# Large attention with a reordered front and side work at named key tiles, experts as 128-row chunks with a spreading product

**Profile.** The page is one execution under the profiler, slowest core; times in us unless marked ns, Lnnn a source line. Parts: engine busy times, 40 slices in busy tenths (PEclk is TensorE's granted clock), DMA queues, the critical chain, the costliest instruction groups (busy, mean ns, idle before and its releaser), DMA issues. The chain is left out here.

```text
span 3132.8 us, 50156 instructions
## 1 busy us (share of the span) xinstructions
PE 2743.6 (88%) x17688; PEld 1779.7 (57%) x17688; DVE 1573.3 (50%) x2714; ACT 1269.2 (41%) x2578; POOL 1234.1 (39%) x656
## 2 busy tenths in 40 slices
PE   6878345599999999999999999999969899999998
PEld 4656224464556455545554655465426577777776
DVE  4756676246445644654465446544529633333332
ACT  4557122134433544444445444544425433333332
POOL 1011000347667766776677657766740000000000
PEclk9989656689999999999999999999979999999999
DMA  1000300111110110111111011101030000000000
GB/s 44 1 16 0 131 0 0 62 42 40 43 38 27 53 42 27 38 53 38 31 38 53 30 39 38 53 27 43 16 161 0 1 1 0 0 0 0 0 0 27
DMA packets 26585, 98.12 MB, mean 31 GB/s; under 512 B 3808, under 2 KB 8544, under 8 KB 25120
## 3 DMA queue, kind: packets, MB, share of 16 engines
q1 hardware_dynamic: 24864, 94.15, 9.1%
q10 hardware_dynamic: 1664, 3.18, 0.3%
HBM read 55.71 MB, written 2.10 MB: 18 GB/s over the span
## 5 line engine op out<-in xcount | busy, mean ns | idle before, releaser
L755 POOL TENSOR_TENSOR cx_acc<-cx_acc,cx_prob 128x1024 f32<-128x1024 f32 (+1 forms) x352 | 835.1, 2373 | 396.6 <-ACT cx_prob L1043 389.2
L1043 ACT ACTIVATE cx_prob<-cx_st 128x512 f32<-128x512 f32 (+1 forms) x832 | 477.5, 596 | 539.4 <-PE cx_st L883 518.1
L1140 DVE TENSOR_REDUCE cx_mhalf<-cx_mx 128x1 f32<-128x804 f32 x512 | 485.7, 987 | 217.8 <-PE cx_mx L859 217.7
L894 PE MATMUL cx_av<-cx_prob,cx_kv 128*64 128x512 f32 (+1 forms) x1664 | 453.6, 624 | 0.0
L882 PE MATMUL cx_st<-cx_q,cx_k 128*128 128x512 f32 (+1 forms) x832 | 368.0, 442 | 42.6 <-ACT cx_prob L1043 42.0
L1606 PE MATMUL moe_gu<-moe_wgu,moe_xnT 128*128 128x352 f32 x1280 | 398.1, 462 | 0.0
L859 PE MATMUL cx_mx<-cx_kp,cx_q 128*128 128x402 f32 x1024 | 303.0, 379 | 62.5 <-DVE cx_mhalf L1140 59.2
L883 PE MATMUL cx_st<-cx_q,cx_k 128*128 128x512 f32 (+1 forms) x832 | 332.8, 400 | 0.0
L859 PEld LDWEIGHTS cx_mx<-cx_kp,cx_q 128*128 128x128 f32 x1024 | 174.1, 193 | 248.2 <-DVE cx_mhalf L1140 186.7
L1606 PEld LDWEIGHTS moe_gu<-moe_wgu,moe_xnT 128*128 128x128 f32 x1280 | 241.8, 191 | 124.4 <-issue 6.7
L1741 DVE SCALAR_TENSOR_TENSOR moe_hid<-moe_silu,moe_coef,moe_gu 128x176 f32<-128x176 f32 x320 | 126.9, 397 | 350.9 <-ACT moe_silu L1669 349.0
(11 more groups left out here) (210 smaller groups left out, 3667.9 us busy)
## 6 DMA issues: line engine op xcount, KB each, us to landing
cx_k<-cx_kp SPq DMA_DIRECT2D x32, 804.0 KB, 3.9
cx_ctx<-in_cx_ctxN SPq DMA_DIRECT2D x32, 416.0 KB, 3.2
cx_ctxr<-in_cx_ctxrN SPq DMA_DIRECT2D x32, 416.0 KB, 4.1
cx_k<-cx_kp SPq DMA_DIRECT2D x32, 402.0 KB, 5.2
moe_wgu<-in_moe_wgu SPq DMA_DIRECT2D x5, 1408.0 KB, 13.6
moe_wd<-in_moe_wd SPq DMA_DIRECT2D x4, 896.0 KB, 24.8
x_all<-in_x SPq DMA_DIRECT2D x1, 2048.0 KB, 4.0
cx_wq<-in_cx_wq SPq DMA_DIRECT2D x1, 2048.0 KB, 12.0
```

Of the source, the lines that this page charges most:

```text
L755: pool.tensor_tensor(acc[rows, :, :], sofar, prob[slot(kt)][rows, :, :], ALU.add).then_inc(s_acc, 1)
L894: last = pe.matmul(av[DCX * p:DCX * p + DCX, :], kv[e][0:nk(kt), kt, :], prob[slot(kt)][0:nk(kt), p, :], start=(kt == 0), stop=(kt == NKT ...
L1043: act.activation(prob[slot(kt)][rows, p, :], st[p][rows, :], ACT.Exp).then_inc(s_exp, 1)
L1140: dve.tensor_reduce(mhalf[:, i // 2, i % 2:i % 2 + 1], mx[i % 2][:, :, 0:KQ], AX.XY, ALU.max)\
```

**Old kernel.**

| what | us |
|---|---|
| median of 3 runs | 3134.79 (3134.65 to 3139.06) |
| the profiled execution, its time | 3134.59 |
| its span | 3132.8 |
| mean granted clock of TensorE | 0.942 |
| PE busy | 2743.6 (88%) |
| DVE busy | 1573.3 (50%) |
| ACT busy | 1269.2 (41%) |
| POOL busy | 1234.1 (39%) |

**Reference program.**

```python
# L1_xattn: 16 heads, queries of 192 with rotary tables, keys and values from kv_c [1601, 64]
q_hk = (hidden_q @ Wq.T).reshape(Bv, Sv, H, K)
q_big = jnp.einsum('bshk,hkq->bshq', q_hk, w_kc_q)
q_big = _apply_rope(q_big, sin_q[None, :, None, :], cos_q[None, :, None, :])
kv_r = _apply_rope(kv_c, sin_k[None], cos_k[None])
q_r = jnp.einsum('bshq,hqr->bhsr', q_big, W_qr)
k_r = jnp.einsum('bld,hdr->bhlr', kv_r, W_kr)
attn = jax.nn.softmax(jnp.einsum('bhsr,bhlr->bhsl', q_r, k_r), axis=-1)
ctx_c = jnp.einsum('bhsl,bld->bhsd', attn, kv_r)
ctx_lat = jnp.einsum('bhsd,hkd->bhsk', ctx_c, w_kc_kv)
out = ctx_lat.transpose(0, 2, 1, 3).reshape(Bv, Sv, H * K) @ Wo.T
...
# L1_ffn: every expert is computed for every row, coef is 0 where it is not chosen
shared = _silu_and_mul(x @ shared_gate_up_w.T) @ shared_down_w.T
shared = shared * jax.nn.sigmoid(x @ sgate_w.T)
routing_weights = jax.nn.softmax((x @ gate_w.T).astype(jnp.float32), axis=-1)
topk_w, topk_ids = jax.lax.top_k(routing_weights, 4)
coef = jnp.sum(jnp.where(topk_ids == e, topk_w, 0.0), axis=-1)
acc = acc + (_silu_and_mul(x @ w13_e.T) @ w2_e.T) * coef[:, None]
```

**Patch.** In the large attention the rotary tables are loaded together with the layer's weights, earlier. In front of the first batch the queries are made ahead of the keys, whose turning lies between the query products; the second batch's keys are turned between the maxima of the first; GpSimd's padding comes behind the first keys. Within the batches the side work gets other key tiles (a table of the number of maxima pieces per key tile, and lists for the query copies), the query copies are cut from two to four parts, and the copy of the odd batch's queries goes from ScalarE to VectorE. In absorb_weights the products of one shape stand next to each other.

The experts are computed transposed: a chunk is 128 of the 3584 (padded) hidden columns on the partitions by 512 rows of x, in 4 groups of rows and 28 chunks. The transposes of the hidden values and their copies are gone. Each row's 17 coefficients, split into three bf16 parts, are turned once a group, and one bf16 product a chunk spreads them over the chunk's 128 partitions by an owner table; VectorE multiplies silu by that and then by the up values. The loop is unrolled, and each group's rows are stored when they are done.

```diff
+    tables = (sb("cx_tab", [P, 2, 3, S]), sb("cx_kcos", [P, NKT, DCX]), sb("cx_ksin", [P, NKT, DCX]))
     shapes = {"wq": [P, CH, D], "wkcq": [P, CH, CQ], "wqrT": [DCX, CH, 2, CQ], "wkrT": [DCX, CH, DCX],
               "wkckv": [P, CH, DCX], "woT": [P, CH, D]}
     raw = {key: prep_sb(f"cx_{key}", shape) for key, shape in shapes.items()}
-    return kept, raw, [(raw[key][tuple(slice(None) for _ in shape)], a[f"cx_{key}"])
-                       for key, shape in shapes.items()]
+    pairs = [(raw[key][tuple(slice(None) for _ in shape)], a[f"cx_{key}"]) for key, shape in shapes.items()]
+    pairs += [(tables[0][:, :, :, :], a["cx_tab"]), (tables[1][:, :, :], a["cx_kcos"]), (tables[2][:, :, :], a["cx_ksin"])]
+    return kept, tables, raw, pairs
...
-            for cs in range(2):
-                for e, tile, rows, cols in ((0, 0, slice(0, P), slice(0, P)), (0, 1, slice(0, 64), slice(P, CQ)),
-                                            (1, 1, slice(64, P), slice(P, CQ)), (1, 2, slice(0, P), slice(0, P))):
+            wide = [(0, 0, slice(0, P), slice(0, P)), (1, 2, slice(0, P), slice(0, P))]
+            narrow = [(0, 1, slice(0, 64), slice(P, CQ)), (1, 1, slice(64, P), slice(P, CQ))]
+            for pieces in (wide, narrow) if j % 2 == 0 else (narrow, wide):
+                for cs, (e, tile, rows, cols) in product(range(2), pieces):
...
-    HEADS_AT = 2
+    HEADS_AT = 1
+    KEEP_AT = (0, 1, 2, 4)
+    ODD_AT = (0, 1)
+    KV_AT = 3
     OUT_AT = 5
     SUM_AT = 4
     KH_AT = 6
@@ -656,11 +656,14 @@
     NEGATE_AT = 9
     ROWS_AT = 11
 
+    PIECES_AT = ((0, 0, 1, 3, 3, 5, 4), (0, 0, 0, 0, 0, 3, 3, 3, 3, 4))
+
     def pieces(e, kt, third):
 
-        start, end = (9, 3 * NEGATE_AT + 3) if e else (4, 3 * QUERIES_AT)
-        first = lambda k: min(max(0, -(-(k - start) * PIECES // (end - start))), PIECES)
-        return range(first(3 * kt + third), first(3 * kt + third + 1))
+        counts = PIECES_AT[e]
+        done = sum(counts[:kt])
+        here = counts[kt] if kt < len(counts) else 0
+        return range(done + (here * third + 2) // 3, done + (here * (third + 1) + 2) // 3)
...
             def before():
+                root(0)
+                rotate(0, 0)
+                rotate(0, 1)
+                sum_keys(0)
+                keep_kl(0)
+                rotate(1, 0)
+                rotate(1, 1)
+                sum_keys(1)
+                pool.wait_ge(s_kr, 2)
                 for i in range(2):
                     pool.memset(k2[i][DCX:P, :].bitcast(F32), 0.0).then_inc(s_set, 1)
                     pool.memset(q2[i][DCX:P, :, :, :].bitcast(F32), 0.0).then_inc(s_set, 1)
@@ -762,13 +774,8 @@
                 for i in range(2):
                     pool.memset(k2[i][DCX:DCX + 1, :].bitcast(F32), 1.0).then_inc(s_set, 1)
                 pool.wait_ge(s_set, 6)
-                root(0)
-                for n in range(2):
-                    rotate(n, 0)
-                    rotate(n, 1)
-                    sum_keys(n)
-                    keep_kl(n)
                 root(1)
+                keep_kl(1)
                 rotate(2, 0)
                 rotate(2, 1)
...
-                        pe.wait_ge(s_q1a, 2 * t + 2)
-                        pe.wait_ge(s_q2a, 2 * t + 2)
+                        pe.wait_ge(s_q1a, 4 * t + 4)
+                        pe.wait_ge(s_q2a, 4 * t + 4)
                     else:
-                        pe.wait_ge(s_q1b, t + 1)
+                        pe.wait_ge(s_q1b, 2 * t + 2)
                         pe.wait_ge(s_q2b, t + 1)
                 if not (is_first(n) and i < 2):
 
...
-                pe.wait_ge(s_set, 6)
-                pe.wait_ge(s_one, 1)
-                for r in range(KROUNDS):
-                    turn_keys(0, r)
                 turn_x(0)
                 for j in range(0, CP + 2, 2):
                     if j < CP:
@@ -926,10 +929,15 @@
                         big(0, j + 1)
                     if j >= 2:
                         effective(0, j - 2)
+                    if j >= 4:
+                        turn_keys(0, j // 2 - 2)
+                turn_keys(0, KROUNDS - 1)
                 for i in range(PIECES):
                     max_scores(0, 0, 0, i)
-                for r in range(KROUNDS):
-                    turn_keys(1, r)
+                    if i % 4 == 3:
+                        turn_keys(1, i // 4)
+                pe.wait_ge(s_set, 6)
+                pe.wait_ge(s_one, 1)
                 max_rows(0, 0)
                 max_rows(0, 1)
                 scores(0, 0, 0, 0, 0)
...
-            def keep_queries(t, g):
+            def keep_queries(t, part):
+                g, e = divmod(part, 2)
                 act.wait_ge(s_eff, t * (CP // 2) + 2 * g + 2)
-                if g == 0 and not is_first(t):
+                if part == 0 and not is_first(t):
 
                     act.wait_ge(s_st, (2 * t - 1) * 2 * NKT)
-                    act.wait_ge(s_q2b, t)
-                for e in range(2):
-                    q = mx[g][DCX * e:DCX * e + DCX, 1, :].rearrange("p (j b s) -> p j b s", b=2, s=S)
-                    for up in range(2):
-                        act.copy(q1[0][DCX * up:DCX * up + DCX, e, 4 * g:4 * g + 4, :], q[:, :, 0, :])
-                    last = act.copy(qs[:, e, 4 * g:4 * g + 4, :], q[:, :, 1, :])
+                q = mx[g][DCX * e:DCX * e + DCX, 1, :].rearrange("p (j b s) -> p j b s", b=2, s=S)
+                for up in range(2):
+                    last = act.copy(q1[0][DCX * up:DCX * up + DCX, e, 4 * g:4 * g + 4, :], q[:, :, 0, :])
                 last.then_inc(s_q1a, 1)
 
-            def odd_queries(t):
-                if not is_first(t):
-
-                    act.wait_ge(s_st, 2 * t * 2 * NKT)
-                for up in range(2):
-                    last = act.copy(q1[1][DCX * up:DCX * up + DCX, :, :, :], qs[:, :, :, :])
-                last.then_inc(s_q1b, 1)
+            def odd_queries(t, up):
+                if up == 0:
+                    act.wait_ge(s_q2a, 4 * t + 4)
+                    if not is_first(t):
+
+                        act.wait_ge(s_st, 2 * t * 2 * NKT)
+                act.copy(q1[1][DCX * up:DCX * up + DCX, :, :, :], qs[:, :, :, :]).then_inc(s_q1b, 1)
...
-                act.wait_ge(s_set, 6)
+                keep_x(0)
                 keep_kh(0)
                 keep_kv(0, 0)
-                for r in range(KROUNDS):
-                    keep_turned(0, 0, 0, r)
-                keep_x(0)
-                for g in range(2):
-                    keep_queries(0, g)
+                keep_queries(0, 0)
+                keep_queries(0, 1)
+                keep_turned(0, 0, 0, 0)
+                keep_turned(0, 0, 0, 1)
+                keep_queries(0, 2)
+                keep_queries(0, 3)
+                keep_turned(0, 0, 0, 2)
+                keep_turned(0, 0, 0, 3)
                 keep_kh(1)
                 for r in range(KROUNDS):
                     keep_turned(1, 0, 1, r)
+                act.wait_ge(s_set, 6)
                 keep_rows(0, 0, 0)
...
-                    if kt == 0 and e == 0:
-                        odd_queries(t)
-                    if kt in (0, 1) and more and e == 1:
-                        keep_queries(t + 1, kt)
-                    if kt == 1 and next:
+                    if kt in ODD_AT and e == 0:
+                        odd_queries(t, ODD_AT.index(kt))
+                    if kt in KEEP_AT and more and e == 1:
+                        keep_queries(t + 1, KEEP_AT.index(kt))
+                    if kt == KV_AT and next:
...
-            def split(t, g):
-                dve.wait_ge(s_q1a, 2 * t + g + 1)
-                for e in range(2):
-                    q = mx[g][DCX * e:DCX * e + DCX, 1, :].rearrange("p (j b s) -> p j b s", b=2, s=S)
-                    last = dve.tensor_tensor(q2[0][0:DCX, e, 4 * g:4 * g + 4, :], q[:, :, 0, :],
-                                             q1[0][0:DCX, e, 4 * g:4 * g + 4, :].bitcast(F32), ALU.subtract)
-                last.then_inc(s_q2a, 1)
+            def split(t, part):
+                g, e = divmod(part, 2)
+                dve.wait_ge(s_q1a, 4 * t + part + 1)
+                if part == 0 and not is_first(t):
+
+                    dve.wait_ge(s_q1b, 2 * t)
+                q = mx[g][DCX * e:DCX * e + DCX, 1, :].rearrange("p (j b s) -> p j b s", b=2, s=S)
+                dve.tensor_copy(qs[:, e, 4 * g:4 * g + 4, :], q[:, :, 1, :])
+                dve.tensor_tensor(q2[0][0:DCX, e, 4 * g:4 * g + 4, :], q[:, :, 0, :],
+                                  q1[0][0:DCX, e, 4 * g:4 * g + 4, :].bitcast(F32), ALU.subtract).then_inc(s_q2a, 1)
 
             def odd_queries(t):
-                dve.wait_ge(s_q1b, t + 1)
+                dve.wait_ge(s_q1b, 2 * t + 1)
                 dve.tensor_tensor(q2[1][0:DCX, :, :, :], qs[:, :, :, :], q1[1][0:DCX, :, :, :].bitcast(F32),
                                   ALU.subtract).then_inc(s_q2b, 1)
...
+                gather(0, 0)
+                normalise(0)
```

(302 more changed lines are left out.)

254 lines of the change are left out of this document (51 added, 203 removed).

**Estimate beforehand.** Waits rather than any engine's busy time were taken to bound the front and batches, TensorE alone the experts. 3135 - 25 - 20 - 22 = 3068 us, range 3035 to 3108 us.

**Effect.** Change in run time: -2.5%.

| | us |
|---|---|
| median after, 4 runs | 3056.66 (3049.98 to 3064.49) |
| median before, 4 runs | 3136.93 (3134.65 to 3139.36) |
| ratio after/before, 95% interval | 0.9745 [0.9718, 0.9772] |
| profiled execution after: time, span | 3064.49, 3062.3 |

The kernel is about 80 us faster. The profiled execution is the slowest of the four after, so its span is 70.5 us shorter.

What follows compares the result with a forecast made beforehand.

Steps and rivals of the forecast that it cites:

- the three places: Front of the large attention, steady batches and experts with what surrounds them: forecast -25, -20 and -22 us.
- The front: Front of the large attention: earlier tables, queries before keys, later padding and second-batch keys between first maxima save 25 us.
- the hole: TensorE idle in the large attention's front, 570 to 580 us and nearly so the next ten; about 20 us should go.
- The batches: Steady batches: freeing a fifth of TensorE's waits, 59 us for maxima and 42 us for exponentials, saves 20 us.
- the new place of the reciprocals and maxima: Steady batches: reciprocals ahead of the maxima, with smaller and moved query copies, should free a fifth of the waits.
- The experts: Experts: net -25 us, about +6 us for ranks ahead of them, -3 us for the last store; together -22 us.
- the turning products that go away: Experts: 448 turnings of hidden rows at 0.156 us each go away, 70 us by the row, nearer 60.
- gate and up products: Experts: these grow from 14080 to 14336 columns a tile, 1.8% of 396 us, so +7 us.
- the 112 spreading products: Experts: new products of 512 columns, at most 0.48 us each, cost 24 to 54 us, bf16 near the low end.
- a longer start: Ahead of the experts: ranks of four tiles instead of one before the first hidden product, about +6 us.
- the smaller last store: End of the experts: the last store is a quarter as large, so -3 us.
- The way to the other side: Batches: packed maxima add 2 us of waits in each of 32, and spreading costs its upper price: 3150 us; slower 0.06.

**Why the prediction was right, and where its terms were off.**

The change made the kernel 80 us faster (3136.93 to 3056.66 us, ratio 0.9745 [0.9718, 0.9772]); forecast were 3068 us, 67 us less, between 3035 and 3108 us. The direction and the three places held; their order did not, since the batches gave more than the experts. The largest single part of the outcome, and its main cause, is the front of the large attention, where TensorE no longer stands idle for the first keys: from the last weight product to the first score product 82.6 us became 50.0 us, 33 of the 80 us. The side work of the batches gave 24 to 30 us and the experts 19 us.

**The front: 25 us forecast, 33 us measured.** The forecast took 20 us of idle TensorE and 5 us of slow clock out of it. TensorE's idle time there fell by 27 us (37.3 to 10.1 us) and the products, the same in number, took 5.5 us less at a mean granted clock of 0.83 instead of 0.67. The mechanism was right, the hole was taken too small. Of the parts, GpSimd's clearing ahead of the first root was worth 7.1 us (put back, the front took 57.1 us), the late load of the tables 3.9 us (53.9 us), and about 22 us are left, by subtraction, for the rest of the new order: queries ahead of the keys, the second batch's keys among the first maxima, and what follows from that on the other engines. That part was not undone by itself, nor taken apart. Before, TensorE waited 22.9 us in one piece for the first keys; after, no wait in the front is longer than 2.7 us. The Trainium skill, TensorE: Matmul & The Clock Gate, Part 1, says that the array's clock has two states, 1.2 and 2.4 GHz, and that the slow one is the default, which activity lifts. The trace agrees as to the levels, 0.50 and 1.00. In the front a fall came in or behind a wait each time (before at 570.5 us, in the wait of 22.9 us, and at 621.7 us, behind one of 3.3 us); ahead of the front it fell without any wait, as told in the last section.

**The batches: 20 us forecast, 24 to 30 us measured, so the size was luck.** The forecast said that a fifth of TensorE's 101 us of waits for maxima and exponentials would go. Three quarters went (59.2 to 17.8 us and 42.0 to 7.3 us, 76 us), and 46 us of that were given back. This step failed: it looked at the two waits and not at what TensorE, arriving earlier, would meet next. It met GpSimd's subtraction for the next keys, 37.9 us in 15 odd batches (5.4 us before), behind a row of sums of 2.4 us each, and 14 us more of maxima at the turning of x. With that subtraction, and ScalarE's rounding ahead of it, one key tile earlier and nothing else changed, the kernel took 3031.19 us, 25.5 us less, and the batches 1591.2 us. With the side work alone changed in the kernel before, it took 3113.24 against 3139.8 us, 27 us less, and the batches 1616.4 against 1646.1 us. The forecast also credited the new place of the reciprocals and maxima. In the even batches these places are worth nothing: put back, the wait for maxima rose from 15 to 40 us, the wait for turning x fell from 16 to 2.5 us, and the batches took 1617.0 us against 1616.3 to 1616.7 us in three kernels with the new places. So the gain comes from the rest of the side work, the cut and moved query copies, the later keeping of the values and the places in the odd batches: an odd batch went from 42.7 to 41.4 us (41.7 us in the profiled execution of the change), an even one from 62.8 to 62.1 us. Which of these does it was not taken apart.

**The experts: 22 us forecast, 19 us measured, with errors that cancel.** The forecast had 60 us for the turning products that go away, 7 us more for gate and up products, a range of 24 to 54 us for the 112 spreading products (28 us in its sum), 25 us less in all, then 6 us for a longer start and 3 us for the smaller last store. By the distances between starts, the 448 turning products had taken 49 us (0.11 us each), the spreading products take 24 us (0.21 us each, the low end; the upper end came from the length of a record of another product), gate and up products 3 us more, and the down products, the same in number, 6 us less, which was not in the forecast. Together that is 28 us. The largest miss is the turning, whose price was read from records that overlap. The Trainium skill, TensorE: Matmul & The Clock Gate, section Back-to-back issue gap, gives 518 cycles at the full clock as the gap of a single product of 512 columns taken by itself, 0.216 us at 2.4 GHz, and about 131 ns in a sustained stream; the spreading product, one a chunk among fp32 products, agrees with the first figure at 0.21 us. The start is 13 us longer, not 6: from the first normalised rows to the first down product 26.4 us pass, of which 11 us are needed products (24 records of gate and up and three spreading products, by their price at full clock), against 2.5 us before to the first gate product of a loop that then ran without a stop. The ranks of four tiles and their split end at 2449.1 us, 18.5 us behind the first normalised rows; the granted clock is 0.71 from 2430 to 2450 us. The smaller last store gave 3.5 us (8.6 to 5.1 us from the last product to the end), as forecast.

**Not in the forecast.** The reordered products with the rotated weights took 14.4 us instead of 19.6 us, and nearly the same (14.3 to 14.4 us) in all five kernels that have the new order, one of them with the tables loaded late as before. And the third small attention started 5.6 us later, 16.1 instead of 10.5 us of wait, because the queue that issues its loads also issues the experts' loads, now 14 instead of 11, before the block ends; with the new experts alone in the kernel before this was there too, and the gain was 12 us (3127.91 against 3139.8 us), not 19. These two nearly cancel.

**The way to the other side** did not come about. Up to five maxima in a key tile cost no 2 us a batch: TensorE's wait for them is 15 us in 63 pieces of at most 0.3 us, and 16 us in 15 pieces at the turning of x, 31.5 us in all, against 56.1 us before in the views of the batches. Its time of 3150 us was added up wrong too: 3068 us, 64 us of waits and 26 us for the spreading products at their upper price (54 in place of 28 us) make 3158 us.

**What to carry to other kernels.**

When side work is moved to free an engine, list what that engine waits for next and when it will get there: here a place one key tile earlier for a 2 us subtraction on GpSimd was worth 25 us, nearly as much as the whole new plan of the batches. In a front where nothing overlaps yet, put first what the bounding engine can do with data that is already there, and clearing of padding last. Price a product in a dense stream by the distance between starts, not by the length of its record.

**What the hardware showed that was not expected.**

- In nine of the 15 odd batches in which TensorE waited 2.5 us for GpSimd, some 3 us at half clock followed, and such a batch took 42.0 us or more against 40.7 us. With the wait taken away no fall is left from 660 to 2190 us, though waits of up to 1.5 us for exponentials are. Waits fell by 16 us and time lost to the clock by 17 us, so the 38 us of waits had cost more than 38 us. The kernel before had such falls too, ten behind waits of 1.65 to 1.8 us, so the change itself neither removed nor added much of this. The Trainium skill, TensorE: Matmul & The Clock Gate, section HAM oscillation, describes a loop whose waits let the clock fall again on each pass. The trace agrees in kind, though not on each pass. Mostly the fall comes behind the wait: the granted clock is 1.00 from 1526 to 1530 us and 0.50 from 1531 to 1533 us; in three of the nine it begins within the last microsecond of the wait.
- 128 small products with the same shapes took 19.6 us in one order and 14.4 us with those of one shape next to each other. In both, the clock fell to its half level in the midst of them although TensorE was never idle there. At full clock a product stood for 0.10 us before (51 in 5.3 us) and 0.08 us after, so the clock is not all of the difference; what makes the rest is not shown. Here the windows view before the fall and behind it, in the kernel before:

```profile
541.20:546.50 5.30, 5.30 (x51) 4.49 (x50) 0.56 (x1) 0.96 (x2) 0.00 (x0) 1.00 0.00 0
547.00:560.60 13.60, 13.60 (x76) 11.39 (x74) 1.19 (x3) 0.96 (x2) 0.00 (x0) 0.50 0.01 1
```

- Issuing one load of 1792 KB held SP's queue for 2.11 us, though the transfer runs in the background (it landed 28.7 us after its issue); in a block that others wait for, loads for later are not free.
